# Head and end of a decoder kernel rebuilt: load order, value rows, weight splits, the last turn and the last norm

## What was changed

In the head: SyncE loads in a new order, with the first context chunk and Wk first; context chunks 2 and 3 go to a free half of `x2` instead of waiting for a buffer; Wq, Wv, Wo, bo and g are loaded ahead of the turned context chunks 2 and 3. The 1 MB of value rows is not loaded any more: the third set of columns is bound with the other two, ScalarE writes `ident` times each column into `e_buf` (16 diagonals), TensorE multiplies a matrix of ones with them, and ScalarE copies the sums into `vb`. The first `qk` product stands behind the second key projection. `late_split` is cut into four pieces that stand at four places of the first round; a sign flip is folded into the split. In the end: the last round's z is turned, split (into `ct_part`) and multiplied down inside `linear`; the last statistics, norm and store go by row tile, the second tile's norm half on ScalarE and half on VectorE. The loop's own body keeps its work.

Cut to its core (left out: bank and semaphore tables, the columns' third set, and repeated context):

```diff
+        def chunk(i, kind, k):
+            return x2[:, 0, (k - 2) * 1024:(k - 1) * 1024] if staged(i, kind, k) else raw_slot(kind, k)
...
-            def consts():
-                sp.dma_start(w_staged, wkt).then_inc(wk_loaded, 16)
-                sp.dma_start(vb[:], bv_v).then_inc(vb_loaded, 16)
+            def out_consts():
+                sp.wait_ge(wk_ready, 1)
+                sp.dma_start(w_staged, wqt).then_inc(wq_loaded, 16)
+                for dst, src in ((wv[:], wvt), (wo[:], wot), (bo8[:], bo), (g16[:], g)):
+                    sp.dma_start(dst, src).then_inc(out_loaded, 16)

             def late_consts():
-                sp.wait_ge(wk_ready, 1)
-                for dst, src in ((w_staged, wqt), (wv[:], wvt), (wo[:], wot), (ar_staged, art), (x2[:, 1, :], bt),
-                                 (bo8[:], bo), (g16[:], g)):
-                    sp.dma_start(dst, src).then_inc(late_loaded, 16)
+                sp.dma_start(x2[:, 1, :], bt).then_inc(bt_loaded, 16)
+                sp.wait_ge(c_lo, 2 * CH)
+                sp.dma_start(ar_staged, art).then_inc(ar_loaded, 16)
...
-                    sp.wait_ge(raw_used, i * NRAW + (n - 1))
-                src = {"c": ctx, "ct": ctxt}[kind]
+                    sp.wait_ge(raw_used, i * NRAW + (n - 3))
...
+            def ahead_first():
+
+                load_raw(0, "c", 0)
+                sp.dma_start(w_staged, wkt).then_inc(wk_loaded, 16)
+                load_raw(0, "c", 1)
+                load_xt(0, 0)
+                load_raw(0, "c", 2)
+                load_raw(0, "c", 3)
+                load_x(0, 0)
+                load_xt(0, 1)
+                load_raw(0, "ct", 0)
+                load_x(0, 1)
+                load_raw(0, "ct", 1)
+                out_consts()
+                load_raw(0, "ct", 2)
+                load_x(0, 2)
+                load_raw(0, "ct", 3)
+                load_x(0, 3)
+                load_xt(0, 2)
+                late_consts()
+                load_xt(0, 3)
...
+            def store_last(i):
+                sp.wait_ge(ln_done[2], (i - 1) * CT_ + 1)
+                sp.dma_start(out[i - 1, 0], x2[:, 0, :]).then_inc(stored, 16)
+                sp.wait_ge(ln_done[2], (i - 1) * CT_ + 2)
+                sp.dma_start(out[i - 1, 1][:, 0:D // 2], x2[:, 1, 0:D // 2]).then_inc(stored, 16)
+                sp.wait_ge(last_half, 2)
+                sp.dma_start(out[i - 1, 1][:, D // 2:D], x2[:, 1, D // 2:D]).then_inc(stored, 16)
...
+            def z_turned(j):
+                pe.wait_ge(*freed(B - 1, "yt", j))
+                free(B, "zt", j)
+                for dt in range(2):
+                    for t in range(CT_):
+                        o = (dt * CT_ + t) * P
+                        last = nc.tensor.transpose(bank("zt", j)[:, o:o + P],
+                                                   x2[:, t, (2 * j + dt) * P:(2 * j + dt + 1) * P], ident[:])
+                last.then_inc(bank_full[bank_of("zt", j)], 1)
+
+            def z_down(j):
+
+                pe.wait_ge(*freed(B, "zt", j))
+                if j == 0:
+                    free(B, "zmid")
+                for dt in range(2):
+                    last = three(bank("zmid")[0:ARW, 0:T], lambda p: ar[:, 2 * j + dt, p, :],
+                                 lambda p: ct_part[:, 2 * j + dt, p, :], j == 0 and dt == 0, j == 7 and dt == 1)
+                last.then_inc(mid_used if j < 7 else bank_full[bank_of("zmid", 0)], 1)
+
+            def v_rows(h):
+
+                pe.wait_ge(diag_made, h // 2 + 1)
+                if h == 3:
+                    pe.wait_ge(vb_ready, 1)
+                mm(ps[5 + h % 3][:, :], gs[:, 0:P], e_buf[:, h * HD:(h + 1) * HD], start=True,
+                   stop=True).then_inc(vb_summed, 1)
+
...
                         if q == NT_ // 2 - 1 and nxt is not None:
                             qk(nxt, 0)
+                        elif q == NT_ // 2 - 1:
+                            z_down(0)
+                            z_turned(3)
+                            z_down(1)
+                            z_turned(4)
...
+                    if nxt is None and s == NT_ + 3:
+                        for j in range(3):
+                            z_turned(j)
+                if nxt is None:
+                    z_down(2)
+                    z_turned(5)
+                    z_down(3)
+                    z_turned(6)
+                    z_down(4)
+                    z_turned(7)
+                    for j in (5, 6, 7):
+                        z_down(j)
...
+                def first_between(c):
+                    if c == 0:
+                        v_rows(2)
+                        v_rows(3)
+                    elif c == 1:
+                        qk(0, 0)
+
                 if ffn:
                     x2_turned(i, 0)
-                kproj(i, 0, [(c, lambda c=c: ffn_first(c)) for c in range(CH)] if ffn else [])
+                kproj(i, 0, [(c, lambda c=c: (ffn_first if ffn else first_between)(c)) for c in range(CH)])
+                if not ffn:
+                    pe.wait_ge(vb_ready, H)
                 av(i, 0)
...
-                    a_sums()
+                    pe.wait_ge(out_loaded, 16 * 4)
...
                 context(i, 2, 2)
+                if not ffn:
+                    a_sums()
...
-                    pe.wait_ge(weights_ready, 1)
+                    pe.wait_ge(weights_ready, 3)
...
             def rest(i):
-                x2_turned(i, 0)
-                for j in range(8):
-                    if j < 7:
-                        x2_turned(i, j + 1)
-                    x2_down(i, j)
                 mid_transpose(i)
                 gated_transpose(i)
                 delta(i, range(8))
...
-                qk(0, 0)
+                v_rows(0)
+                v_rows(1)
...
+            def v_diagonals(h):
+
+                act.wait_ge(bound, 1)
+                for n in range(h * DT_, (h + 1) * DT_):
+                    last = activation(e_buf[:, n * P:(n + 1) * P], ident[:], ACT.Copy, scale=cols[:, 2, n:n + 1])
+                if h % 2 == 1:
+                    last.then_inc(diag_made, 1)
+
+            def v_copied(h):
+                act.wait_ge(vb_summed, h + 1)
+                activation(vb[:, h * HD:(h + 1) * HD], ps[5 + h % 3][:, :], ACT.Copy).then_inc(vb_ready, 1)

...
+            def zt_hi_parts(j):
+                act.wait_ge(*full(B, "zt", j))
+                activation(ct_part[:, 2 * j:2 * j + 2, HI, :], bank("zt", j)[:, :].rearrange("p (k n) -> p k n", k=2),
+                           ACT.Copy).then_inc(x2t_hi, 1)
...
+                if nxt is None:
+                    zt_hi_parts(0)
+                    zt_hi_parts(1)
...
+                else:
+                    for j in range(2, 8):
+                        zt_hi_parts(j)
...
             def first():
-                for c in range(CH):
-                    c_split_hi(0, c)
+                c_split_hi(0, 0)
+                act.wait_ge(ident_made, 2)
+                v_diagonals(0)
+                v_diagonals(1)
+                c_split_hi(0, 1)
+                v_copied(0)
+                c_split_hi(0, 2)
+                v_diagonals(2)
+                v_diagonals(3)
+                c_split_hi(0, 3)
+                for h in range(1, H):
+                    v_copied(h)
...
             def rest(i):
-                for j in range(8):
-                    x2t_hi_parts(i, j)
                 mid_copies(i)
                 gates_exp(i)
                 gated_hi_part(i)
-                x3_norm(i)
+                act.wait_ge(ln_nmr[2], i)
+                activation(x2[:, 0, :], x2[:, 0, :], ACT.Identity, bias=nmr[:, 2, 0:1],
+                           scale=rstd[:, 2, 0:1]).then_inc(ln_done[2], 1)
+                act.wait_ge(ln_nmr[2], i + 1)
+                activation(x2[:, 1, 0:D // 2], x2[:, 1, 0:D // 2], ACT.Identity, bias=nmr[:, 2, 1:2],
+                           scale=rstd[:, 2, 1:2]).then_inc(ln_done[2], 1)
...
                 if 0 in tiles:
+                    if isinstance(i, int):
+                        pool.wait_ge(vb_ready, h + 1)
                     pool.wait_ge(x_loaded[h], i * 16 + 16)
...
             def first():
                 for c in range(CH):
                     c_split_lo(0, c)
-                    if c == 2:
-                        pool.wait_ge(vb_ready, 1)
-                        xv_make(0, 0)
+                xv_make(0, 0)
...
             def rest(i):
                 root(i - 1, 1)
-                root(i - 1, 2)
+                last_root(0)
+                last_root(1)
...
             def split(dst, src, k, sign=1.0):
                 s3 = src.rearrange("p (k n) -> p k n", k=k)
                 if sign != 1.0:
-                    link(v.tensor_scalar(s3, s3, sign, None, ALU.mult))
-                link(v.tensor_copy(dst[:, :, HI, :], s3))
-                link(v.tensor_tensor(dst[:, :, LO, :], s3, dst[:, :, HI, :].bitcast(F32), ALU.subtract))
```

(204 more changed lines are left out.)

13 lines of the change are left out of this document (9 added, 4 removed).

## What the kernel has to compute

```python
# binding attention, 4 heads of 512; alpha = mean(|w|) per head
bind = lambda w: alpha * sign(w)            # as (hard - w) + w in float32
Q, K, V = xh * bind(bv_q), xh * bind(bv_k), xh * bind(bv_v)
attn = where(causal, sigmoid(4 * Q @ K.T / sqrt(512)), 0)
x = layernorm(x + attn @ V)
# linear attention over the channel axis (256), 8 heads of 64
q, k, v = Wq @ x, Wk @ ctx, Wv @ ctx        # per batch, (512, 2048)
q, k = softmax(q, over the 64) / 8, softmax(k, over the 2048)
out = Wo @ ((k @ v.T) applied to q) + bo
x = layernorm(x + out / norm(out) * g * 16)
# mixture of 4 experts of rank 16, top 2 by router
delta = sum_e gate_e * (x @ A_e.T) @ B_e.T * 4
x = layernorm(x + delta)
```

## Where the time went without the edit

| what | before |
|---|---|
| time, median of 3 runs (lowest to highest) | 2537.84 us (2537.69 to 2538.26) |
| the profiled execution: time, span | 2538.43 us, 2536.7 us |
| granted TensorE clock, mean | 0.989 |
| busy over the span: TensorE, VectorE, ScalarE, GpSimd | 95%, 76%, 59%, 40% |
| TensorE busy, 0 to 60 us | 25.1 us of 60 |
| TensorE busy, 80 to 110 us | 29.96 us of 30 |
| TensorE busy, 2480 to 2537 us | 29.5 us of 57 |
| moved by DMA, 0 to 10, 40 to 50, 50 to 60 us | 299, 363, 1 GB/s |

### Profiler output for the unedited kernel

How to read it: one execution, slowest core, us unless ns; L and a number is a source line. 1 busy time by engine, 2 the same in 40 slices (tenths; PEclk the granted TensorE clock), 3 DMA queues, 4 the chain that set the end, 5 groups by cost and what they waited for, 6 DMA issues and landing times.

```text
span 2536.7 us, 50331 instructions
## 1 busy us (share of the span) xinstructions
PE 2397.7 (95%) x15300; PEld 2079.9 (82%) x15300; DVE 1937.9 (76%) x4446; ACT 1493.7 (59%) x4754; POOL 1023.0 (40%) x833
## 2 busy tenths in 40 slices
PE   4999999999999999999999999999999999999995
PEld 3888888888888888888888888888788888888884
DVE  6577877878687777877878777777877778778775
ACT  2383765747557474664737657475574846647373
POOL 5162451625425253361624526154251533615241
PEclk7999999999999999999999999999999999999997
DMA  5111121202212212122111212112122121221100
GB/s 202 42 46 55 68 101 68 84 28 74 84 68 92 75 35 67 68 92 76 52 50 70 99 68 84 40 63 84 68 92 75 35 67 68 92 76 61 41 35 34
DMA packets 51404, 176.33 MB, mean 70 GB/s; under 512 B 5024, under 2 KB 5152, under 8 KB 46752
## 3 DMA queue, kind: packets, MB, share of 16 engines
q1 hardware_dynamic: 51104, 172.70, 19.4%
HBM read 139.13 MB, written 33.55 MB: 68 GB/s over the span
## 4 chain that ended last, share of the span: by engine, by line
PE 49%; issue 24%; POOL 20%; ACT 3%; DVE 2%; POOLq 1%; DMA 0%; ACTq 0%; SPq 0%; DVEq 0%
PE bank L354 9%; PE bank L356 9%; PE bank L355 9%; POOL e_buf L971 7%; PE bank L376 6%; PE bank L365 5%; POOL c_part L936 5%; POOL yr L976 3%; PE bank L398 3%; POOL c_part L960 3%; PE bank L492 2%; PE bank L446 2%; POOL xv L956 2%; ACT e_buf L690 1%; ACT c_part L744 1%
## 5 line engine op out<-in xcount | busy, mean ns | idle before, releaser
L756 ACT ACTIVATE e_buf<-bank,qmin 128x64 f32<-128x64 f32 x1024 | 310.2, 323 | 176.3 <-DVE e_buf L1289 175.1
L971 POOL TENSOR_TENSOR e_buf<-e_buf,qrden 128x512 f32<-128x512 f32 x256 | 270.1, 1055 | 255.2 <-DVE qrden L1304 249.6
L354 PE MATMUL bank<-m_part,t_part 128*128 128x256 f32 x1024 | 311.9, 305 | 38.9 <-DVE t_part L1313 38.9
L354 PE MATMUL bank<-ct_part,t_part 128*128 128x256 f32 x1024 | 308.8, 302 | 19.3 <-DVE t_part L1162 18.2
L356 PE MATMUL bank<-ct_part,t_part 128*128 128x256 f32 x1024 | 289.8, 283 | 0.0
L355 PE MATMUL bank<-ct_part,t_part 128*128 128x256 f32 x1024 | 289.7, 283 | 0.0
L355 PE MATMUL bank<-m_part,t_part 128*128 128x256 f32 x1024 | 289.2, 282 | 0.0
L356 PE MATMUL bank<-m_part,t_part 128*128 128x256 f32 x1024 | 289.2, 282 | 0.0
L1162 DVE TENSOR_TENSOR t_part<-bank,t_part 128x512 fp32r<-128x512 f32 x256 | 173.8, 690 | 132.0 <-ACT t_part L701 129.6
L966 POOL TENSOR_TENSOR rstd<-ve,minus_half 128x2 f32<-128x2 f32 x48 | 33.2, 691 | 563.2 <-DVE ve L1203 560.5
L701 ACT ACTIVATE t_part<-bank 128x512 fp32r<-128x512 f32 x256 | 149.7, 598 | 178.3 <-PE bank L356 152.2
(11 more groups left out here) (153 smaller groups left out, 7129.5 us busy)
## 6 DMA issues: line engine op xcount, KB each, us to landing
xt_buf<-in_xt SPq DMA_DIRECT2D x64, 512.0 KB, 5.8
raw<-in_ctx SPq DMA_DIRECT2D x64, 512.0 KB, 5.2
xa<-in_x SPq DMA_DIRECT2D x64, 512.0 KB, 4.9
raw<-in_ctxt SPq DMA_DIRECT2D x64, 512.0 KB, 3.3
out<-x SPq DMA_DIRECT2D x32, 1024.0 KB, 4.1
vb<-in_bv_v SPq DMA_DIRECT2D x1, 1024.0 KB, 7.4
x<-in_bt SPq DMA_DIRECT2D x1, 1024.0 KB, 9.0
x<-in_art SPq DMA_DIRECT2D x1, 544.0 KB, 8.1
```

Source lines behind the costliest of these rows:

```text
L354: mm(dst, stat(HI), mov(HI), start=first, stop=False)
L756: one = activation(e_buf[:, o + h * LD:o + (h + 1) * LD], bank("q", s)[:, h * LD:(h + 1) * LD], ACT.Exp, bias=qmin[:, s % 2, h:h + 1], sca ...
L971: tt(v, v, qrden[:, n % 2, :].unsqueeze(2).to_broadcast([P, LH, LD]), ALU.mult).then_inc(q_norm, 1)
```

## Timing with the edit

| what | before | after |
|---|---|---|
| time, median (lowest to highest) | 2538.05 us (2537.69 to 2538.54) | 2519.53 us (2518.81 to 2520.02) |
| the profiled execution: time, span | 2538.43 us, 2536.7 us | 2520.02 us, 2518.3 us |
| granted TensorE clock, mean | 0.989 | 0.996 |
| TensorE busy, 0 to 60 us | 25.1 us | 46.5 us |
| period of the loop (worked out below) | 153.78 us | 154.43 us |

What follows compares the result with a forecast made beforehand. The prediction took TensorE's standstill in the first round and the serial end as the limits, with GpSimd limiting the changed head. Its sum was 2537.8 - 28 + 3 - 4.5 - 3, about 2505 us, range 2494 to 2519.

Steps and rivals of the forecast that it cites:

- the head's gain: Head: the third chunk of context products should start near 34 us in place of 62.81, about 28 us gained.
- The limit of the first round: First round: TensorE stalls 18.2 us ahead of the third context chunk, whose t_part VectorE splits only after all late weights.
- The engine named: Head after the change: GpSimd limits it, with context splits, a value product and turned splits, about 24 us.
- I charge 3 us: First round: moved weight splits, some 10 us of VectorE, sit between work that TensorE consumes; 3 us lost.
- The end: After the loop: turning z inside the linear tail gains 4.5 us, last norm and store by tile 3 us.
- the turn of z: End: turning z and multiplying it down, 13.5 us as a serial chain, falls to about 9 us; 4.5 us gained.
- norm and store: End: last norm and store by row tile, about 4 us less, minus 1 us for a second set of small statistics.
- forecast "slower" case: Head: longer chains hold av until about 60 us, inserted splits stall the first round 10 us; about 2545 us, slower 0.03.

## Review

### Why the prediction was partly right, and where its sum failed

The change took 18.5 us off (2538.05 to 2519.53), where 33 had been forecast (2505, range 2494 to 2519). The main cause of the gain is that TensorE no longer stands in the first round for weights that VectorE prepared in one piece ahead of work TensorE needed: its 18.2 us wait is gone, and with these weight splits moved (and a small product and copy that go with them), in the old load order and with the old end, the old kernel took 2526.4 us against 2537.7. The main cause of the missing gain is the place of VectorE's code: the loop takes 154.43 us a round instead of 153.78, 15 times, though its work is the same, and of the head's gain another 5.7 us were lost in the first round, to a small product that VectorE waited for.

- **The limit of the first round was read rightly.** VectorE's order behind the late weights made the wait. With the splits moved alone that wait of 18.2 us fell to 0.36 us (3.1 us of waiting for loads stayed), and the key projections of head 1 started at 50.1 us instead of 67.8.
- **The size of the head's gain was a little too large.** The third chunk of context products was put at 34 us, by adding up GpSimd's splits; it started at 38.7 (62.8 before), so 24.1 us were gained and not 28. The engine named was wrong: the chain ran through TensorE, which spends 5.5 us on making value rows and waits 6.7 us for their diagonals. That price was left out.
- **"I charge 3 us" for weight splits among the first round's work: a wrong cause and too small.** The lead over the kernel before fell by 5.7 us in the first round (24.7 to 19.0), and not through the splits. VectorE waits 3.3 us for a small product on TensorE ahead of the columns that everything else needs. With product and copy moved to the end of the first round and the splits left where they are, the kernel took 2514.1 us instead of 2519.5, and the lead was 24.5 us again.
- **The step that failed: the sum had no term for the loop between head and end.** It took a loop with the same work to have the same time. Its period rose by 0.65 us, 9.8 us from the first to the last query slice. Four one-element VectorE instructions ahead of the loop brought the period back to 153.77 us and the time to 2512.1. The old kernel, with nothing changed but 124 such instructions in idle time, went to 154.42 us a round and to 2545.8 us. The place is shown to be the cause. How it acts is argued: both kernels load their code during the run, and a block's border that falls behind an instruction that VectorE must finish first would leave a pause (0.50 us, without a semaphore to wait for), while elsewhere work that is queued up covers it. Two counts bear this out. In VectorE's program the two instructions that pause in each round of the new loop stand 384 apart, three times 128. And the old kernel with its loop's code 128 instructions further on kept 153.77 us a round.
- **The end was about right.** 7.5 us were forecast (4.5 for the turn of z, 3 for norm and store). From the last query slice to the end the lead grew by 9.2 us (9.2 to 18.4). Of these, 3.2 come before the last y squares, and were not forecast. They belong to the code's place and not to the new end: in the profiled executions this stretch took 10.4 to 10.5 us wherever the loop's code lay at the new place, with the old end as with the new, and 12.1 or 13.7 us at the old place, again with either end. A pause of VectorE of 2.0 us stands in it at the old place and not at the new one; why the old place has two values stays open. The turn brought 3.2 (lead 12.4 to 15.6 us between the last y squares, 2491.84 us before and 2479.46 after, and the copy behind the down product, 2508.78 and 2493.22) and the norm and store 2.8.

Added up, by the leads: 24.7 - 5.7 - 9.8 + 3.2 + 3.2 + 2.8 = 18.4 us, the difference of the two spans. With both losses undone the kernel took 2507.6 us, 2.6 us from the forecast, so the rest of the sum holds, in part by luck: the head was put 3 to 4 us too high, and the 3 us charged for the splits, which cost next to nothing, made up for it. The forecast "slower" case, with the value rows holding everything until 60 us, did not come: they were there in time for the first attention product that uses them, at 26.8 us.

### What to carry to other kernels

A change ahead of a hardware loop also moves the loop's code. Compare the loop's period before and after from two rows of an instruction that comes once a round; where the work is the same and the period is not, shift the code by a few idle instructions on the engine that pauses before blaming anything else. Small one-time work (a copy, a sum) belongs where nothing behind it is waited for: in an engine's fixed order, a wait of 3 us for a 0.4 us product holds up everything after it.

### What the runs showed of the hardware that was not expected

Where a loop's code lies on VectorE is worth 0.65 us in 154 us here, and it works both ways: the place that costs the changed kernel's loop 9.8 us takes a pause of 2.0 us out of the code after it. With four more instructions the loop gained 9.5 us up to the last query slice, and 7.7 us of them were left at the end of the span. The page of the profile counts instruction loads beside the data (157 packets with 1.29 MB on one queue, some 8.2 KB each, and 143 with 2.34 MB on another, some 16.4 KB each). Of these, 10 and 9 fall into one round in the middle of the run (1000 to 1154 us of the kernel before), so code is fetched throughout the run.

The Trainium skill, "Runtime: NRT & Kernel Launch", section "Instruction fetch mechanics", says that an engine's code is refilled in blocks of 16 KiB, or 256 instructions, and that crossing a border is "mostly hidden". The trace agrees with that for the loop at its old place, where no such pause shows. It does not for the new place, where two places a round lose 0.38 and 0.26 us, nor for the 2.0 us behind the loop at the old place, if these are such crossings, as argued. The runs fit steps of 128 instructions on VectorE and not 256: 124 instructions more gave the same period and the same pause as four fewer, and 128 more gave the old period. Counted from the start of VectorE's program, the instruction that pauses in the new loop's fifth query slice, the one in its heads and the one that pauses 2.0 us behind the old loop have the numbers 193, 577 and 705, which are 3 times 128 and once 128 apart. Which queue loads VectorE's code no run here tells.
